# Another order of opening, norms, drain and experts' choice in an audio tower kernel

**Profiler page.** The page is one execution under the profiler, slowest core; times in us unless marked ns, Lnnn a source line. Parts: engine busy times, 40 slices in busy tenths (PEclk is TensorE's granted clock), DMA queues, the critical chain, the costliest instruction groups (busy, mean ns, idle before and its releaser), DMA issues.

```text
span 179.5 us, 4730 instructions
## 1 busy us (share of the span) xinstructions
PE 161.8 (90%) x1912; PEld 110.1 (61%) x1912; DVE 128.4 (72%) x240; ACT 99.4 (55%) x175; POOL 69.9 (39%) x70
## 2 busy tenths in 40 slices
PE   7796988959899979999999989799999999999980
PEld 4352233524568658878787868677667777667750
DVE  2426844697898967997686967458657966977993
ACT  2004204664677858888789896766391783762200
POOL 6400704635579945722933333333040421412400
PEclk9999999999999999999999999999999999999997
DMA  1999990084113500000000000000000100100101
GB/s 17 309 350 377 378 166 0 11 234 112 42 50 96 150 19 4 4 4 0 4 4 4 0 5 0 5 4 0 0 20 5 21 13 9 21 12 15 23 15 28
DMA packets 14542, 11.36 MB, mean 63 GB/s; under 512 B 8216, under 2 KB 14520, under 8 KB 14520
## 3 DMA queue, kind: packets, MB, share of 16 engines
q1 hardware_dynamic: 12723, 10.67, 20.6%
q10 hardware_dynamic: 1797, 0.39, 1.1%
HBM read 10.23 MB, written 0.82 MB: 62 GB/s over the span
## 4 chain that ended last, share of the span: by engine, by line
PE 65%; DVE 9%; ACT 8%; DMA 8%; SPq 6%; issue 3%; ACTq 0%; DVEq 0%
PE bank L1040 15%; DMA x_sb<-in_x_dram 8%; PE bank L878 7%; PE bank L905 6%; PE bank L928 6%; PE bank L917 6%; PE bank L891 5%; SPq L271 5%; ACT GXall L441 4%; PE bank L942 3%; PE bank L859 3%; PE bank L852 3%; DVE ysel L779 3%; PE bank L869 3%; DVE x_sb L776 3%
## 5 line engine op out<-in xcount | busy, mean ns | idle before, releaser
L358 POOL TENSOR_TENSOR Ex<-Ex,rrec 128x752 f32<-128x752 f32 x16 | 23.4, 1460 | 32.8 <-DVE rrec L678 32.8
L389 POOL TENSOR_TENSOR h_fine<-x_sb,h_coarse 128x752 fp32r<-128x752 f32 x8 | 14.4, 1801 | 40.5 <-DVE gates_sq L768 21.9
L776 DVE TENSOR_TENSOR x_sb<-bank,gates_sq 128x512 f32<-128x512 f32 x24 | 16.5, 687 | 9.5 <-PE bank L1040 9.4
L1040 PE MATMUL bank<-wd_coarse,h_coarse 128*128 128x512 f32 x48 | 21.9, 455 | 0.0
L676 DVE TENSOR_REDUCE rsum<-Ex 128x16 f32<-128x752 f32 x16 | 14.9, 933 | 9.5 <-ACT Ex L446 9.3
L441 ACT COPY GXall<-bank 128x504 f32<-128x504 f32 x32 | 17.1, 589 | 4.9 <-PE bank L878 4.9
L1040 PE MATMUL bank<-wd_fine,h_coarse 128*128 128x512 f32 x48 | 18.9, 394 | 0.0
L1040 PE MATMUL bank<-wd_coarse,h_fine 128*128 128x512 f32 x48 | 18.9, 394 | 0.0
L779 DVE TENSOR_REDUCE ysel<-x_sb 128x64 f32<-128x512 f32 x24 | 16.5, 686 | 0.8
L905 PE MATMUL bank<-ident,Ex 111*128 111x111 f32 x128 | 15.6, 264 | 1.1 <-ACT C L458 1.1
L666 DVE TENSOR_REDUCE rmax<-bank 128x16 f32<-128x752 f32 x16 | 14.7, 919 | 1.8 <-PE bank L891 1.8
(11 more groups left out here) (107 smaller groups left out, 287.8 us busy)
## 6 DMA issues: line engine op xcount, KB each, us to landing
x_sb<-in_x_dram SPq DMA_DIRECT2D x8, 750.0 KB, 11.9
wb<-wrows SPq DMA_DIRECT2D x16, 188.0 KB, 3.5
out_dram<-osb SPq DMA_DIRECT2D x23, 23.5 KB
wd_sb<-in_L_ffn_Wd_dram SPq DMA_DIRECT2D x2, 256.0 KB
k_sb<-in_L_attn_K_dram ACTq DMA_DIRECT2D x2, 64.0 KB, 4.9
VOg<-in_L_attn_VO_dram ACTq DMA_DIRECT2D x4, 32.0 KB, 6.7
w_sb<-in_L_ffn_W_dram SPq DMA_DIRECT2D x2, 64.0 KB
out_dram<-osb SPq DMA_DIRECT2D x7, 3.2 KB
```

The source lines that it names most:

```text
L358: pool.tensor_tensor(v, v, rrec[k % 2][:, :].unsqueeze(2).to_broadcast([P, 16, NW]), ALU.mult).then_inc(s_pn, 1)
L776: link(dve, nc.vector.tensor_tensor(z[:, j % 2, :, :], psY[j].rearrange("p (c e) -> p c e", e=E), gate[:, 2 * j + b2, :].unsqueeze(1).to_b ...
L1040: last = mm(psY[j], h[t % 2][:, c, t0:t0 + P], w[:, c, :], start=(c == 0 and i == 0), stop=(c == HCH - 1 and i == 2))
```

**Timings so far.**

- Time, median of 3 runs: 181.41 us (181.26 to 182.04)
- The profiled execution's time: 181.29 us
- Its span: 179.5 us
- TensorE (PE) busy: 161.8 us, 90%
- VectorE (DVE) busy: 128.4 us, 72%
- ScalarE (ACT) busy: 99.4 us, 55%
- GpSimd (POOL) busy: 69.9 us, 39%
- Chain that ended last: PE 65%, DVE 9%, ACT 8%, DMA 8%
- Mean granted TensorE clock: 0.994
- Unread matmuls (L821): 32 records, 14.6 us

**Reference program.**

```python
# x: (64, 64, 375), padded to 376 = 47 windows of 8
scores = einsum('bwkf,of->bwko', xp, w) + b
h = sum(xp * softmax(scores, over the window), over the window)      # (64, 47, 64)

n = layernorm(h)
q = einsum('btd,hrd->bhtr', n, Q); k = einsum('bud,hrd->bhur', n, K)  # 8 heads, R = 32
attn = softmax(einsum('bhtr,bhur->bhtu', q, k) / sqrt(64))
h = h + einsum('bhtd,hde->bte', einsum('bhtu,bud->bhtd', attn, n), VO)

n = layernorm(h)
H = gelu(n @ W1 + b1)                       # 256 wide
probs = softmax(H @ Wg + bg); e = argmax(probs)
h = h + probs[e] * (H @ Wd[e] + bd[e])
```

**Patch.** The work is the same but for the matmuls that nobody reads; only places in the engines' lists change.

- Opening: no unread matmuls behind the first score of x, the first norm's centring before the last score, its inverse root before the second group's exponential and its scaling before that group's sum. The product and window sum of round 10, and window sums 8 and 9, come earlier.
- Norm 1: its swap before the scores of step 3; the exponential of step 2 behind the first transposed copy and the swap's copy. Norm 2: scaling before the row sum of its step. Norms 4 and 5: inverse root and scaling one step later.
- Drain: ScalarE's table load behind the copies of the last step, and another order of transposes, projections, contexts, hidden matmuls and gates.
- Experts: the next gates one block earlier, the turn one block earlier, the choice inside the mix of the odd tile, behind its second block, and the copy of the gates before the table load.

```diff
--- before.py
+++ after.py
@@ -217,10 +217,10 @@
             return pair, g, i // 4, i % 4
 
 
-        PRODUCTS = {1: [9], 2: [10], 3: [11], 4: [12], 5: [13], 6: [14], 7: [15]}
+        PRODUCTS = {1: [9, 10], 2: [11], 3: [12], 4: [13], 5: [14], 6: [15]}
 
         SUMS_AHEAD = {8: [15]}
-        SUMS = {4: [10, 11], 5: [12], 6: [13], 7: [14]}
+        SUMS = {4: [11], 5: [12], 6: [13], 7: [14]}
         MEAN_AT = {9: 3, 12: 4, 14: 5}
         VAR_AT = {9: 3, 12: 4, 14: 5}
 
@@ -493,8 +493,8 @@
             for n in range(4):
                 copy_weights(n)
             spread(0)
+            inverse_root(0)
             window_exp(1)
-            inverse_root(0)
             swapped(0)
             copy_weights(4)
             copy_weights(5)
@@ -508,9 +508,9 @@
             spread(1)
             inverse_root(1)
             exp(1)
-            exp(2)
             evac_t(0)
             swapped(1)
+            exp(2)
             evac_c(0)
             evac_g(4)
             for i in range(4, NSTEP + 1):
@@ -522,8 +522,8 @@
                     inverse_root(2)
                 if live(i - 1):
                     exp(i - 1)
-                if i == NSTEP:
-                    act.preload_act_table_set("gelu_and_others")
+                if i - 1 in VAR_AT and i > 10:
+                    inverse_root(VAR_AT[i - 1])
                 if i in VAR_AT:
                     spread(VAR_AT[i])
                 if live(i - 3):
@@ -532,8 +532,10 @@
                     swapped(SWAP_AT[i])
                 if live(i + 1):
                     evac_g(i + 1)
-                if i in VAR_AT:
+                if i in VAR_AT and i < 10:
                     inverse_root(VAR_AT[i])
+                if i == NSTEP:
+                    act.preload_act_table_set("gelu_and_others")
 
             act.wait_ge(s_fload, FLOADS)
             gelu(0)
@@ -562,10 +564,10 @@
                     spread(MEAN_IN[2 * q])
                 gelu(2 * q + 3)
                 coarse_hidden(2 * q + 2)
+                evac_gates(q + 1)
                 act.preload_act_table_set("natural_log_exp_and_others")
                 if 2 * q in MEAN_IN:
                     inverse_root(MEAN_IN[2 * q])
-                evac_gates(q + 1)
                 gate_exp(q + 1)
 
         @block.vector
@@ -694,8 +696,8 @@
             window_sum(2)
             window_sum(3)
             window_max(1)
+            scale(0)
             window_total(1)
-            scale(0)
             window_probs(1)
             direct(4)
             direct(5)
@@ -708,20 +710,21 @@
             window_sum(7)
             max_sub(1)
             row_sum(0)
+            window_sum(8)
             scale(1)
             max_sub(2)
             row_sum(1)
             max_sub(3)
-            window_sum(8)
+            window_sum(9)
             row_sum(2)
-            window_sum(9)
+            window_sum(10)
             for i in range(4, NSTEP + 1):
                 if i in MEAN_AT:
                     centred(MEAN_AT[i])
+                if i == 6:
+                    scale(2)
                 if live(i - 1):
                     row_sum(i - 1)
-                if i == 6:
-                    scale(2)
                 for n in SUMS_AHEAD.get(i, []):
                     window_sum(n)
                 if live(i):
@@ -730,11 +733,14 @@
                     window_sum(n)
                 if live(i - 4):
                     residual(i - 4)
-                if i in VAR_AT:
+
+                if i in VAR_AT and i < 10:
                     scale(VAR_AT[i])
+                if i - 1 in VAR_AT and i > 10:
+                    scale(VAR_AT[i - 1])
             evac_t(NSTEP - 2)
+            residual(NSTEP - 3)
             evac_c(NSTEP - 2)
-            residual(NSTEP - 3)
             nc.vector.tensor_tensor(gsel[:, :].rearrange("p (b e) -> p b e", b=2),
                                     ident[:, :].rearrange("p (b c) -> p b c", b=2)[:, :, 0:E],
                                     ident[:, :].rearrange("p (b c) -> p b c", b=2)[:, :, 32:32 + E], ALU.add).then_inc(s_gsel, 1)
@@ -785,6 +791,9 @@
                         residual(NSTEP - 1)
                     if j == 1 and t in MEAN_IN:
                         centred(MEAN_IN[t])
+                    if j == 1 and b2 == 1 and t + 1 < NT:
+
+                        choose(q + 1)
                 if t < NT - 1:
                     dve.wait_ge(s_ys, t * 3 + 3)
                     dve.wait_ge(s_yb, q + 1)
@@ -798,7 +807,6 @@
                 if t - 1 in MEAN_IN:
                     scale(MEAN_IN[t - 1])
                 if t % 2 == 1 and t + 1 < NT:
-                    choose((t + 1) // 2)
                     set_gates((t + 1) // 2)
 
         @block.tensor
@@ -953,7 +961,6 @@
                 last = mm(psQK[:, h * F:(h + 1) * F], k_sb[:, h, :, :].rearrange("r b d -> r (b d)"), q_sb[:, h, :], start=True, stop=True)
             last.then_inc(s_qk, 1)
             score(0, 1)
-            idle_work(2)
             score(1, 0)
             pe.wait_ge(s_sel, 4)
             early_round(0)
@@ -963,16 +970,12 @@
             score(1, 2)
             early_round(3)
             score(1, 3)
-            idle_work(1)
             score(1, 4)
-            idle_work(2)
-            score(1, 5)
             pe.wait_ge(s_vset, 14)
             centre(0)
-            idle_work(1, 2)
+            score(1, 5)
             pe.wait_ge(s_qkc, 1)
             variance(0)
-            idle_work(2, 2)
             exchanged(0)
             early_round(4)
             early_round(5)
@@ -991,14 +994,12 @@
             flip_x(3)
             make_g(3)
             centre(1)
-            idle_work(1, 4)
             variance(1)
             scores(2)
-            idle_work(2, 4)
             pe.wait_ge(s_pool, EARLY)
             transpose_p(0)
+            exchanged(1)
             scores(3)
-            exchanged(1)
             context(0)
             flip_x(4)
             make_g(4)
@@ -1085,14 +1086,14 @@
                     project(i - 4)
 
             transpose_p(NSTEP - 2)
+            project(NSTEP - 3)
+            context(NSTEP - 2)
             hidden(1)
-            context(NSTEP - 2)
-            project(NSTEP - 3)
+            transpose_p(NSTEP - 1)
             gates(0)
-            transpose_p(NSTEP - 1)
             project(NSTEP - 2)
+            context(NSTEP - 1)
             turn(0)
-            context(NSTEP - 1)
             pe.wait_ge(s_sub, NSTEP)
             pe.wait_ge(s_wcoarse, HCH)
             pe.wait_ge(s_wfine, HCH)
@@ -1116,12 +1117,12 @@
                 block_of(2 * q + 1, 0)
                 if 2 * q in MEAN_IN:
                     variance(MEAN_IN[2 * q])
+                if more:
+                    gates(q + 1)
                 block_of(2 * q + 1, 1)
                 if more:
-                    gates(q + 1)
+                    turn(q + 1)
                 block_of(2 * q + 1, 2)
-                if more:
-                    turn(q + 1)
 
 # ---- launch: one core; inputs and outputs as the reference has them ----
 _INS = ['x','L0_tok_w','L0_tok_b','L0_attn_Q','L0_attn_K','L0_attn_VO','L0_ffn_W1','L0_ffn_b1','L0_ffn_Wg','L0_ffn_bg','L0_ffn_Wd','L0_ffn_bd']
```

**Outcome.** Run time went up by 1.2%.

The changed kernel takes 183.63 us (median of 4 executions, 183.06 to 184.47) against 181.33 us before (181.17 to 182.04, 4 executions). The ratio is 1.012 with a 95% interval of 1.009 to 1.015: it is slower by 2.3 us, where 179.1 us was forecast. The profiled execution took 184.47 us, the slowest of the four, and its mean granted clock of TensorE is 0.949, against 0.994 before; the other three had 0.957, 0.961 and 0.961.

The account below looks back on a forecast made before the run. TensorE was taken to bound the kernel, busy 90% of the span. The terms 0.8 + 0.8 + 1.2 + 1.3 - 1.8 = 2.3 us saved gave 179.1 us, range 177.5 to 180.8 us.

Parts of the forecast that it names:

- five gains and losses by order alone: Opening 0.8, second norm's swap 0.8, step 6 1.2 and drain 1.3 us gained; expert loop 1.8 us lost; sum 2.3 us.
- the one on the unread matmuls: Claim that the unread matmuls filled idle time, so that their removal gives little.
- The argument against this: Against a lower clock in the opening: the clock fell only in the last slice, after TensorE had ended.
- The way to a slower kernel that the prediction named: TensorE sparse at 12 to 16 and to 30 us, clock falls, some 6 us of matmuls double: about 184 us; slower 0.07.
- The expert loop: Next gates' turn before the odd tile's third block delays mix, scaling and hidden matmuls: 0.9 us twice, 1.8 us lost.
- The gains at norms 1 and 2: Second norm's swap moves into a gap, 0.8 us; at step 6 the scaling moves ahead of a row sum, about 1.2 us.
- The gain of 0.8 us in the opening: Centring ahead of the last score lets the scaling fit into that wait; second set of window weights 0.8 us earlier.
- The gain of 1.3 us in the drain: Inverse root behind transposed copy, table load behind context copy: waits of 0.61 and 1.13 us go; 1.3 us counted in all.
- returns part of this: In the drain, the reordered end of the pipeline gives back part of the two waits saved, leaving 1.3 us.

**Why the prediction was wrong.**

The forecast was 179.1 us, from five gains and losses by order alone, and the kernel takes 183.63 us, against 181.33 us before. Of the 4.5 us between forecast and result 2.4 go with the unread matmuls, which the forecast put at about nothing, and 2.1 with opening, norms and drain, which were to save 4.1 us and saved 2.0.

The step that failed was the one on the unread matmuls: they filled idle time, so that taking them out would give little. Their removal was the main cause of the measured outcome. With all eleven put back into the changed kernel it took 181.21 us, 2.4 us less; with the expert loop in its old order as well, they make the difference between 183.03 and 179.44 us; and taken alone out of the kernel before, they raised it from 181.41 to 185.15 us, where the four fastest of ten executions alone give 1.4 us. They filled idle time in the old order, as the prediction said, but they also help to hold the granted clock. Without them it lay at 0.50, which is 1.2 of 2.4 GHz, from 12 to 20 us and from 32 to 36 us in the changed kernel's trace, and the needed matmuls of the opening took 1.7 to 1.8 times as long (1.73 instead of 1.01 us for spreading the second weights, 1.53 instead of 0.87 us for the products with Q and K). The argument against this, that the clock before fell only after TensorE had ended, was too weak: it said what happens with the unread matmuls there, not without them. The way to a slower kernel that the prediction named was this one, and it was given too small a chance (0.07 for slower). That its time of about 184 us came near is in part luck: it had some 6 us of matmuls double, which added to the 179.1 us of the forecast would be 185.1 us, where the missing matmuls cost 2.4 us, and the rest came from gains that failed.

The first fall of the clock in the changed kernel's trace, inside the stretch from 8 to 12 us, comes before the place of the first missing matmul at about 12 us, so it can't be their effect. Kernels that are alike up to there differ in it: PEclk from 8 to 12 us was 0.80, 0.83 and 0.96 in the three traces without any of the eleven, 0.78, 0.90, 1.00 and 1.00 in the four with all of them, and 1.00 in the one with the first five. What the missing matmuls change is how long the clock stays low and whether it falls again: it was back by 16 us in the trace of the changed kernel with the unread matmuls and the old expert loop (0.67 from 12 to 16, then 1.00), and went on at 0.50 to 28 us in that of the kernel before without the unread matmuls; the mean clocks, 0.976 to 0.999 against 0.928 to 0.971, say the same of all executions of these two kernels. A second fall, between 28 and 40 us, is in all three traces without any of the eleven and in the one with the first five, and in none of the four with all of them. The Trainium skill, in "TensorE: Matmul & The Clock Gate", section "What's actually happening", says that the monitor behind the clock gate watches how busy the engine has been, and that its watch "doesn't reset when your kernel starts". This would fit the traces, in which the same order of work up to 12 us was granted clocks from 0.78 to 1.00; that it is the reason, none of them shows.

The expert loop was forecast right: the turn of the next gates (small matmuls and transposes that lay their scores out by position), moved ahead of the third block of the odd tile, delays that block's mix, the scaling behind it and so the hidden matmuls. Forecast were 0.9 us, twice; the trace shows 1.02 us of waiting at each, and with the unread matmuls in place the old order of the loop brought 1.8 us (181.21 to 179.44 us).

The gains at norms 1 and 2 were right too: 0.8 and 1.2 us forecast, 1.0 and 1.35 us by the marks of the traces. Norm 1's swap moved into a gap, at 47.16 us with the unread matmuls and the old expert loop back, where TensorE had waited 0.69 us for VectorE before, and the wait of 1.29 us at step 6 is gone. Neither was run by itself.

The gain of 0.8 us in the opening was right as a mechanism and didn't reach the end. With only the five first unread matmuls back the second weights were spread 1.06 us earlier (29.66 instead of 30.72 us), and a fall of the clock right behind took it. With all eleven back and a clock of 1.00 throughout the opening they were spread at 30.47 us, 0.25 us earlier: an unread matmul then stands between the last score and norm 0's variance, which in the new order is on the path. From that score's start to that variance's it was 1.51 us with it (24.85 to 26.36) and 0.77 us without (24.68 to 25.45), which is nearly all of the 0.8 us by which the two differ. So in the new order this one unread matmul, two records, costs time of the path; it was not taken out by itself. In the changed kernel the centring ahead of the last score held that score until 26.66 us.

The gain of 1.3 us in the drain was wrong; the drain lost 0.3 us. The two waits of TensorE there were to go with ScalarE's inverse root and table load moved back. The later inverse root left the wait of 0.61 us for the transposed copy as it was: ScalarE then stood idle for 1.07 us ahead of that copy, waiting for TensorE's transposes, so the inverse root was not what held it. The wait of 1.13 us for the context copy did shrink to 0.20 us, with the table load behind that copy. But the turn of the first gates now stood behind the last context, so the experts' choice started late, VectorE's last context copy, which stands behind that choice, came late as well, and the last projection waited 0.78 us for it. With the turn alone put back ahead of the context that wait went, and the time fell from 179.44 to 178.81 us. The prediction had only said that the reordered end "returns part of this", without following the copy on VectorE.

In sum, by medians: opening, norms and drain together save 2.0 us (181.41 to 179.44), the expert loop's order costs 1.8 us (to 181.21), and the missing matmuls 2.4 us (to 183.63). How long the clock stays low differs from one execution to the next, so their share isn't sharp: 2.4, 3.6 and 3.7 us in the three pairs of kernels, and 1.4 us in the last pair by its fastest executions alone.

**What to carry to other kernels.**

Matmuls that nobody reads can be work that the kernel needs: take them out alone first, compare the granted clock of several executions and not of one, and look at what the engine must do right behind the stretches that get sparse. When something is moved ahead on an engine, follow all that now stands behind it on that engine and on the one that reads it: here 0.9 us of turning ahead of a block cost the full 1.0 us twice, by way of two instructions on VectorE. An order gained in the opening is worth its time only if the clock lasts until the work that it brought forward.

**What was not expected of the hardware.**

The granted clock fell with no long idle time of TensorE: in the changed kernel's trace the only gap between the opening's first matmuls and the fall inside the stretch from 8 to 12 us was 0.94 us (7.63 to 8.57 us), and the engine was busy 3.43 of those 4 us. It stayed at 0.50 with 3.71 and 4.00 of 4 us busy, from 16 to 24 us, in the kernel before without the unread matmuls. Busy time alone therefore doesn't tell whether the clock holds, the less so as the same matmuls show as more busy time at the low clock (the spreading's eight records 1.73 us against 1.01). In the same program it also differed between executions, from 0.973 to 0.999 in the mean for the kernel before (but for the three long executions, at 0.964, 0.752 and 0.561) and from 0.928 to 0.971 without the unread matmuls: the latter spread the times over 4.6 us (182.11 to 186.67).
